# Attention and a feed-forward block on one core: three of five vectors rotated first, all tables on VectorE, and group 0's slots in the order of later groups

### What is the reference?

```python
xn = _layernorm(x, axis=-1)
q, k, v = (xn @ Wq.T), (xn @ Wk.T), (xn @ Wv.T)      # split into heads
q, k = _rms_norm(q, q_norm_w), _rms_norm(k, k_norm_w)
q = q * cos + _rotate_half(q) * sin                  # k likewise; the first row is left as it is
scores = jnp.einsum('bhqd,bhkd->bhqk', q, k)         # k, v repeated for 4 heads
attn = jax.nn.softmax(scores, axis=-1)
out = jnp.einsum('bhqk,bhkd->bhqd', attn, v) @ Wo.T
# feed-forward, for blk in range(3):
y = _qlora_linear(h, ...)                            # 4-bit weights with scales, plus a low-rank term
y = _gelu(_layernorm(y, gamma, beta))
h = _qlora_linear(y, ...) + h
# result: x + out + h
```

### What was edited?

1. The columns of the projections are reordered, so that the two query heads needed last stand first. Rotation 0 on VectorE covers only the other three vectors (`FIRST`, 192 of 320 columns); GpSimd rotates the remaining pair (`SECOND`) after it.
2. The cosine and sine tables are all built by VectorE, ahead of and behind the split of the normalised rows; GpSimd built the wide ones before.
3. In rotation 1 GpSimd stops after the power; the add and the last multiplication are done by VectorE, behind the sixteen maxima of group 0. GpSimd waits for both ahead of rotation 2.
4. The projections of group 2's first two row tiles go to the two score banks in the opening, and the rest move up by one slot. The filler is 6, 3 and 5 matmuls where it was 10, 2, 3 and 6.
5. In group 0 a slot's order is now: scores, a maximum, PV, a maximum, scratch work.

```diff
-MAX_HI = 3
+MAX_HI = 4
-GROUP_0 = {0: [("proj", 2, 1)], 1: [("proj", 2, 2)], 2: [("proj", 2, 3)], 3: [("proj", 3, 0)], 4: [("proj", 3, 1)],
-           5: [("proj", 3, 2)], 6: [("maxrow", 0, 1), ("turn", 1, 0)], 7: [("proj", 3, 3), ("turn", 1, 1)],
-           8: [("turn", 1, 2)], 9: [("xn_turn", 1)], 10: [("lora", 0)], 11: [("lora", 1)], 13: [("turn", 2, 0)],
+GROUP_0 = {0: [("proj", 2, 2)], 1: [("proj", 2, 3)], 2: [("proj", 3, 0)], 3: [("proj", 3, 1)], 4: [("proj", 3, 2)],
+           5: [("proj", 3, 3)], 6: [("maxrow", 0, 1)], 7: [("turn", 1, 0)], 8: [("turn", 1, 1)],
+           9: [("turn", 1, 2)], 10: [("xn_turn", 1), ("lora", 0)], 11: [("lora", 1)], 13: [("turn", 2, 0)],
            14: [("maxrow", 1, 0), ("turn", 2, 1)], 15: [("turn", 2, 2)]}
...
+        FIRST, SECOND = slice(P, NQK), slice(0, P)
...
@ GpSimd
-            pool.wait_ge(tab_in, 16 * 2)
-            pool.wait_ge(xn_tok_ready, 1)
-            for c in range(2):
-                build_table(nc.gpsimd, 0, c)
...
+            pool.wait_ge(rotated_ready, 1)
+            pair = rotated[0][:, :, SECOND]
+            nc.gpsimd.tensor_tensor(pair, raw[0][:, :, SECOND], cos_w[:, :, SECOND], ALU.mult).then_inc(early_pair_step, 1)
...
+            nc.gpsimd.tensor_tensor(pair4, pair4, pair_rs.unsqueeze(3).to_broadcast([P, NT, 2, DH]),
+                                    ALU.mult).then_inc(early_pair_ready, 1)
...
                 nc.gpsimd.tensor_tensor(rms_rs[:], sum_eps[:], minus_half[:], ALU.pow).then_inc(pool_step, 1)
+                if m == 1:
+                    return
...
-            pool.wait_ge(rotated_ready, 1)
             rotate(1, last_two(1), 1, squares_done=True)
             next_xn(1)
             pool.wait_ge(deq, 1)
             nc.gpsimd.tensor_tensor(deq_w, deq_w, scale_rep, ALU.mult).then_inc(deq, 1)
+            pool.wait_ge(pool_step, 6)
+            pool.wait_ge(rotated_ready, 2)
             rotate(2, last_two(2), 0, squares_done=True)
@ TensorE
-            keep_busy(10, score_ps[0][:])
+            keep_busy(6, score_ps[0][:])
             for j in (1, 0):
                 turn_heads(early["turn", 0, j], 0, 0, j)
...
+            pe.wait_ge(w_lo_ready, 3)
+            project_to(score_ps[0], 2, 0).then_inc(early_proj_full, 1)
+            first_max_tile(0)
+            first_max_tile(1)
+            project_to(score_ps[1], 2, 1).then_inc(early_proj_full, 1)
+            first_max_tile(2)
+            first_max_tile(3)
+            keep_busy(3, pv_ps[1][:])
             first_max_row(0)
             first_max_tile(4)
             first_max_tile(5)
-            keep_busy(6, score_ps[1][:])
+            pe.wait_ge(early_pair_ready, 1)
+            for t in range(NT):
+                last = nc.tensor.transpose(pv_ps[1][:, t * P:(t + 1) * P], rotated[0][:, t, SECOND], ident[:])
+            last.then_inc(early_turn_full, 1)
+            pe.wait_ge(first_row_read, 1)
+            keep_busy(5, pv_ps[0][:])
...
             for s in range(SLOTS):
                 score_tile(0, 0, s)
+                tiles = GROUP_0_MAX.get(s, [])
+                for m, tile in tiles[0:1]:
+                    group_0_max(m, tile)
+                if s >= NT:
+                    pv_tile(s // NT - 1, 0, s // NT - 1, s % NT)
+                    for m, tile in tiles[1:]:
+                        group_0_max(m, tile)
                 for use in GROUP_0.get(s, []):
...
-                if s >= NT:
-                    pv_tile(s // NT - 1, 0, s // NT - 1, s % NT)
@ VectorE
             split_w(0)
+            dve.wait_ge(tab_in, 16 * 2)
+            build_table(nc.vector, 0, 0)
+            build_table(nc.vector, 1, 0)
             split_xn(0, full(dve, early["xn_turn", 0])[:])
-            dve.wait_ge(tab_in, 16 * 2)
-            for c in range(2):
-                build_table(nc.vector, 1, c)
+            build_table(nc.vector, 0, 1)
+            build_table(nc.vector, 1, 1)
             split_w(1)
-            split_w(2)
             rotate_0()
-            sum_squares(1, 1)
-            split_w(3)
             for s in range(NT):
                 reduce_max(0, s)
             split(early["turn", 0, 1], 0, 0, 1)
             split(early["turn", 0, 0], 0, 0, 0)
+            sum_squares(1, 1)
             reduce_max(0, 4)
             reduce_max(0, 5)
+            split_w(3)
...
             for s in range(12, 16):
                 reduce_max(0, s)
+            dve.wait_ge(pool_step, 5)
+            nc.vector.tensor_tensor(rotated[1][:], rotated[1][:], crossed[:], ALU.add).then_inc(pool_step, 1)
+            dve.wait_ge(pool_step, 6)
+            d3 = rotated[1][:].rearrange("p t (j d) -> p (t j) d", d=DH)
+            nc.vector.tensor_tensor(d3, d3, rms_rs[:].unsqueeze(2).to_broadcast([P, NT * NV, DH]),
+                                    ALU.mult).then_inc(rotated_ready, 1)
```

More of the change, by code:

```diff
@@ L51 @@
 MAX_TWICE_1 = (5, 6, 7)
-MAX_HI = 3
-GROUP_0 = {0: [("proj", 2, 1)], 1: [("proj", 2, 2)], 2: [("proj", 2, 3)], 3: [("proj", 3, 0)], 4: [("proj", 3, 1)],
-           5: [("proj", 3, 2)], 6: [("maxrow", 0, 1), ("turn", 1, 0)], 7: [("proj", 3, 3), ("turn", 1, 1)],
-           8: [("turn", 1, 2)], 9: [("xn_turn", 1)], 10: [("lora", 0)], 11: [("lora", 1)], 13: [("turn", 2, 0)],
+MAX_HI = 4
+GROUP_0 = {0: [("proj", 2, 2)], 1: [("proj", 2, 3)], 2: [("proj", 3, 0)], 3: [("proj", 3, 1)], 4: [("proj", 3, 2)],
+           5: [("proj", 3, 3)], 6: [("maxrow", 0, 1)], 7: [("turn", 1, 0)], 8: [("turn", 1, 1)],
+           9: [("turn", 1, 2)], 10: [("xn_turn", 1), ("lora", 0)], 11: [("lora", 1)], 13: [("turn", 2, 0)],
            14: [("maxrow", 1, 0), ("turn", 2, 1)], 15: [("turn", 2, 2)]}
 GROUP_0_MAX = {0: [(0, 6), (0, 7)], 2: [(0, 8), (0, 9)], 3: [(0, 10), (0, 11)], 4: [(0, 12), (0, 13)],
-               5: [(0, 14), (0, 15)], 8: [(1, 0), (1, 1)], 9: [(1, 2)], 10: [(1, 3)], 11: [(1, 4), (1, 5)],
+               5: [(0, 14), (0, 15)], 9: [(1, 0), (1, 1)], 10: [(1, 2), (1, 3)], 11: [(1, 4), (1, 5)],
                12: [(1, 6), (1, 7)], 13: [(1, 8)], 14: [(1, 9), (1, 10)], 15: [(1, 11), (1, 12)]}
@@ L231, in attention_ffn @@
         early_rms = sem("early_rms")
+        early_pair_step = sem("early_pair_step")
+        early_pair_ready = sem("early_pair_ready")
+        early_proj_full = sem("early_proj_full")
+        early_proj_read = sem("early_proj_read")
         early_turn_full = sem("early_turn_full")
@@ L281, in attention_ffn @@
         EARLY = [("xn_turn", 0)] + [("proj", g, t) for g in range(2) for t in range(NT)]
-        EARLY += [("proj", 2, 0), ("turn", 0, 1), ("turn", 0, 0)]
+        EARLY += [("turn", 0, 1), ("turn", 0, 0)]
         EARLY += [use for s in range(SLOTS) for use in GROUP_0.get(s, [])]
@@ L332, in attention_ffn @@
         ALL = slice(None)
+        FIRST, SECOND = slice(P, NQK), slice(0, P)
+        NF = NV - 2
+        second_cells = slice(NT * NF, NT * NV)
         block = ctx.enter_context(nc.Block())
@@ L377, in _ @@
             copy_hi(0, 0)
+            place_first(0, max_first[:])
             copy_hi(0, 1)
-            place_first(0, max_first[:])
             place_first(1, max_row[0][0:NT, :])
@@ L443, in _, with early_power @@
             layernorm_power(1, 1, slice(0, NT))
-            pool.wait_ge(tab_in, 16 * 2)
-            pool.wait_ge(xn_tok_ready, 1)
-            for c in range(2):
-                build_table(nc.gpsimd, 0, c)
-            for part in range(2):
-                cells = slice(part * 2 * NV, (part + 1) * 2 * NV)
+            def early_power(part, cells, done):
                 pool.wait_ge(early_half, part + 1)
                 nc.gpsimd.tensor_tensor(early_rs[:, cells], early_sum_eps[:, cells], minus_half[:, cells],
-                                        ALU.pow).then_inc(early_rms, 1)
+                                        ALU.pow).then_inc(done, 1)
+            for part in range(2):
+                early_power(part, slice(part * 2 * NF, (part + 1) * 2 * NF), early_rms)
             pool.wait_ge(tables_set, 4)
+            for t in (NT - 2, NT - 1):
+                read(pool, early["proj", 0, t])
+            pool.wait_ge(rotated_ready, 1)
+            pair = rotated[0][:, :, SECOND]
+            nc.gpsimd.tensor_tensor(pair, raw[0][:, :, SECOND], cos_w[:, :, SECOND], ALU.mult).then_inc(early_pair_step, 1)
+            for s in range(2):
+                nc.gpsimd.tensor_tensor(halves(crossed[:])[:, :, 0:2, s, :], halves(raw[0][:])[:, :, 0:2, 1 - s, :],
+                                        halves(sin_w[:])[:, :, 0:2, s, :], ALU.mult).then_inc(early_pair_step, 1)
+            pool.wait_ge(early_pair_step, 3)
+            nc.gpsimd.tensor_tensor(pair, pair, crossed[:, :, SECOND], ALU.add).then_inc(early_pair_step, 1)
+            early_power(2, second_cells, early_pair_step)
+            pool.wait_ge(early_pair_step, 5)
+            pair4 = pair.rearrange("p t (j d) -> p t j d", d=DH)
+            pair_rs = early_rs[:, second_cells].rearrange("p (t j) -> p t j", j=2)
```

(75 more changed lines are left out.)

### What does the profiler show before the change?

The page is one execution under the profiler, slowest core; times in us unless marked ns, Lnnn a source line. Parts: engine busy times, 40 slices in busy tenths (PEclk is TensorE's granted clock), DMA queues, the critical chain, the costliest instruction groups (busy, mean ns, idle before and its releaser), DMA issues.

```text
span 562.1 us, 9765 instructions
## 1 busy us (share of the span) xinstructions
PE 545.5 (97%) x3708; PEld 490.1 (87%) x3708; DVE 382.5 (68%) x780; ACT 323.5 (58%) x624; POOL 284.2 (51%) x172
## 2 busy tenths in 40 slices
PE   3799999999999999999999999999999999999998
PEld 2567889898999989899899989999899998889897
DVE  6985897677766776766666677666667766665423
ACT  4657557576575737557554755757465564636341
POOL 4799918648093562918457390845729093000000
PEclk9989999999999999999999999999999999999999
DMA  7021210100010000100001000100001010010000
GB/s 210 19 59 39 57 37 2 21 20 19 20 37 21 3 19 20 39 21 13 17 11 39 20 20 20 20 25 15 20 19 39 20 21 17 3 39 1 21 1 19
DMA packets 11166, 15.25 MB, mean 27 GB/s; under 512 B 1424, under 2 KB 8368, under 8 KB 11120
## 3 DMA queue, kind: packets, MB, share of 16 engines
q1 hardware_dynamic: 11120, 14.63, 11.3%
HBM read 5.05 MB, written 1.05 MB: 11 GB/s over the span
## 4 chain that ended last, share of the span: by engine, by line
PE 93%; DVE 3%; ACT 2%; issue 1%; DMA 0%; POOL 0%; DVEq 0%; POOLq 0%
PE pv_ps L782 37%; PE score_ps L768 11%; PE score_ps L769 10%; PE max_ps L723 10%; PE scratch_ps L696 8%; PE scratch_ps L702 2%; PE scratch_ps L899 2%; PE scratch_ps L910 2%; PE scratch_ps L704 2%; PE scratch_ps L703 2%; PE scratch_ps L803 1%; PE scratch_ps L804 1%; PE scratch_ps L805 1%; PE max_ps L731 1%; PE score_ps L811 1%
## 5 line engine op out<-in xcount | busy, mean ns | idle before, releaser
L782 PEld LDWEIGHTS pv_ps<-v_one,probs 128*128 128x128 f32 x2016 | 264.0, 191 | 22.2 <-issue 1.3
L782 PE MATMUL pv_ps<-v_one,probs 128*128 128x65 f32 x2016 | 252.5, 268 | 0.0
L1021 DVE TENSOR_REDUCE neg_max<-max_ps 128x1 f32<-128x512 f32 x256 | 173.1, 685 | 70.6 <-PE max_ps L723 64.8
L558 ACT ACTIVATE probs<-score_ps 128x512 f32<-128x512 f32 x256 | 152.3, 595 | 118.8 <-PE score_ps L769 114.9
L768 PE MATMUL score_ps<-q_split,k_hi 128*128 128x512 f32 x256 | 121.0, 472 | 0.0
L769 PE MATMUL score_ps<-q_hi,k_lo 65*128 65x512 f32 x256 | 101.3, 396 | 0.0
L723 PE MATMUL max_ps<-k_hi,q_split 128*128 128x512 f32 x237 | 94.4, 401 | 0.9 <-DVE neg_max L1021 0.8
L463 POOL TENSOR_TENSOR rotated<-raw 128x1280 f32<-128x1280 f32 x12 | 28.3, 2361 | 108.5 <-ACT v_one L524 108.5
L1014 DVE TENSOR_TENSOR q_split<-scratch_ps,q_hi 64x512 fp32r<-64x512 f32 x62 | 42.7, 689 | 19.8 <-ACT q_hi L538 19.3
L723 PEld LDWEIGHTS max_ps<-k_hi,q_split 128*128 128x128 f32 x237 | 44.7, 190 | 12.1 <-DVE neg_max L1021 2.3
L471 POOL TENSOR_TENSOR rms_rs<-sum_eps,minus_half 128x20 f32<-128x20 f32 x15 | 53.2, 3544 | 1.2
(11 more groups left out here) (136 smaller groups left out, 667.6 us busy)
## 6 DMA issues: line engine op xcount, KB each, us to landing
q_split<-q_hi SPq DMA_DIRECT2D x32, 256.0 KB, 3.0
out_tok<-x SPq DMA_DIRECT2D x5, 256.0 KB, 3.3
out<-out_tok SPq DMA_DIRECT2D x3, 256.0 KB, 3.6
xn_t<-w_proj SPq DMA_DIRECT2D x1, 576.0 KB, 5.9
h<-x SPq DMA_DIRECT2D x2, 256.0 KB, 3.2
o_tok<-wo SPq DMA_DIRECT2D x1, 512.0 KB, 3.4
q_hi<-max_row SPq DMA_DIRECT2D x31, 4.0 KB
o_tok<-qweights SPq DMA_DIRECT2D x1, 384.0 KB, 5.3
```

The costliest lines, as they stand in the source:

```text
L558: nc.scalar.activation(probs[s // NT % 2][:, s % NT, :], score_ps[s % 2][:], ACT.Exp).then_inc(exp_done, 1)
L782: last = nc.tensor.matmul(pv_ps[hd % 2][:, c * 65:(c + 1) * 65], probs[hd % 2][:, kc, c * P:(c + 1) * P], v_one[slot][:, kc, :], start=(kc ...
L1021: nc.vector.tensor_reduce(neg_max[slot][:, s:s + 1], max_ps[s % 2][:], AX.X, ALU.max, negate=True).then_inc(max_done, 1)
```

### What were the times without the change?

| what | value |
|---|---|
| time, median of 3 | 563.64 us |
| the profiled execution's own time | 563.88 us |
| its span | 562.1 us |
| TensorE matmul busy | 545.5 us, 97% |
| VectorE busy | 382.5 us, 68% |
| ScalarE busy | 323.5 us, 58% |
| GpSimd busy | 284.2 us, 51% |
| TensorE in the chain that ended last | 93% |

### What was predicted before the run?

TensorE was taken to bound the kernel from about 65 us to the end. 563.64, less 0.4 for passing the turn of vectors 3 sooner, plus 2.3 for the slower clock, gave 565.5 us, range 562.2 to 567.0.

### What happened to the run time?

The edit cost 4.4% of the run time.

The changed kernel takes 588.75 us (median of 4 runs, 587.08 to 590.67), against 563.54 us before on the same chip: 1.0442 times as long, 95% interval 1.0403 to 1.048. It is 25 us slower. Its profiled execution took 588.58 us, with a span of 586.8 us where the one before had 562.1 us.

The account below looks back on a forecast made before the run.

Parts of the forecast that it names:

- The earlier start: Opening: VectorE rotates 192 of 320 columns, done near 18 us; heads turned near 19.2, first scores some 3.5 us earlier.
- The last of group 0's maxima: Head group 0 on VectorE: the last maxima end at 41.1 us, against 44.3 before, with the sum of squares among them.
- The moved passes: Rotation 1's last two passes, on VectorE behind the maxima: 1.5 us each, to 44.1; GpSimd's rotations 2-3 then 30.03 us.
- The turn of vectors 3: First turn of vectors 3: TensorE arrives near 70.5 us, idles about 3.6, passes only 0.4 us sooner than before.
- The clock: After the idle at the turn of vectors 3: slower level for some 5 us, costing about 2.3 us.
- The prediction's way to not slower: Maxima end 2 us earlier than expected, TensorE's idle shrinks below 2 us and the clock holds: 561.3 us.

### Why was the prediction wrong?

The main cause of the 25 us is TensorE's clock. The change put VectorE's sum of squares (1.40 us) and weight split (2.51 us) between the first eight maxima, so TensorE waited 1.19 and 2.19 us in slots 0 and 1; near 31 us, between these waits, its clock fell to 1.2 GHz, and it stayed there to 89 us, although TensorE was busy with hardly a gap from 34.2 us on. Slots 2 to 13 took 52.7 us against 28.5 before. The number that shows it: with filler matmuls (matmuls whose results are not used) put into these waits and into one more in slot 9, all other work and order unchanged, the clock was 1.00 from 35 us on and the kernel took 569.5 us, 1.0075 times the time before, where the change alone had taken 588.75 us, 1.0442 times.

Point by point:

- The earlier start. The prediction had VectorE done with the three vectors near 18 us, the heads turned near 19.2 and the first scores 3.5 us earlier. Measured: 18.2, 18.90, and 4.4 us earlier. The mechanism was right and the size a little low.
- The last of group 0's maxima. The prediction put the end of the last of the sixteen at 41.1 us, with the sum of squares as the only work that it names among them. Measured: 52.7. This step failed first: it did not follow who waits for these maxima, and the weight split, which it does not name, took 2.60 us from start to end beside GpSimd's multiplication (28.49 to 31.40 us). The eighth maximum was done at 34.2 us, only 0.6 us before the 34.8 of the kernel before, so 3.8 of the 4.4 us won were gone by slot 2. The rest of this miss is the clock: from the eighth maximum to the last it took 18.5 us, and 9.5 before, with TensorE's part at the lower level.
- The moved passes. The prediction has two passes at 1.5 us on VectorE, and 30.03 us from the start of rotation 2 to the end of rotation 3 on GpSimd. Measured: 1.48 and 1.49 us, and 30.4 us. These prices held.
- The turn of vectors 3 (group 3's, which rotation 3 makes) as the place where the time is set. The prediction had TensorE arrive near 70.5 us and idle for 3.6 until rotation 3 was done. In the changed kernel rotation 3 ended at 86.1 us and TensorE came at 99.3, so there was no idle time there. With the clock held by filler the wait does exist, but it was 0.68 us.
- The clock. The prediction saw that an idle time could bring on the lower level, but put it in the wrong place (the turn of vectors 3, not slots 0 and 1) and gave it some 5 us and a cost of 2.3. It was low for some 58 us, and about 20 of the 25 us are its cost, as that much came back with the filler. This is the step that made the miss large. The prediction gives no source for its 5 us; the nearest case is the opening of the kernel before, where the clock was low from 29.1 to 32.5 us. But there six dense filler matmuls (28.88 to 31.65 us) ran in that stretch, and in the changed kernel no filler stands behind the waits. With twelve such matmuls added in slot 2 the clock fell at 36.0 us, before them, and was up again at 39.4, within them (37.01 to 41.13 us).
- The prediction's way to not slower, with the maxima ending 2 us earlier, the clock holding and 561.3 us: it did not come, and with the clock held the changed kernel was still 0.75% slower than before.

Two parts of the change each bring a low stretch by themselves. With the sum of squares and the split put back ahead of the maxima and the row statistics behind the eighth, the waits in slots 0 and 1 were gone and the kernel took 576.68 us. The larger part of what was left began in slot 9: the new slot order puts a maximum 0.7 us behind the turn that it needs, TensorE waited 1.67 us for ScalarE's rounding, and the clock was low from 55 to 79 us. And the two instructions moved alone in the kernel before cost about 10 us (576.41 us, ratio 1.0177), without any other part of the change.

What stays open: why the slots' own work brings the clock back in slot 7 in one kernel and only in slots 13 to 15 in others, with TensorE busy in each; and why the clock falls behind a wait in one execution and holds behind the same wait in another, so that the share of each single wait is argued from where the falls stand, and not shown.

### What carries over to other kernels?

Where TensorE bounds a kernel, a short wait is not priced by its length: read the granted clock behind it, and what ended the low stretch the last time, before giving it a cost. If a change makes another engine late at the start of a dense stretch, look for the first place where TensorE will stand still, not only for the last. Filler in the gaps shows the price of the clock apart from that of the wait; but it takes its own time where the engine comes late, so what is left with it is no clean price of the wait.

### What did the runs show of the hardware?

- TensorE at 1.2 GHz can be busy without a gap and stay there: 44.7 of 44.7 us busy from 43.8 to 88.5 us, granted clock 0.50. The Trainium skill, "TensorE: Matmul & The Clock Gate", Part 1, says that the lower level is the default and that activity releases it. The run with twelve dense matmuls, which had the clock back in 3.4 us, agrees with that; the 44.7 us, busy by the records, do not, and the measurement decides.
- A fall can come well behind the wait: behind the same wait of 1.67 us in slot 9 the clock fell 0.8, 2.5 and 2.6 us after its end, in three kernels that have it without filler.
- The length of a wait does not tell whether the clock falls. Behind one of 1.19 us in the changed kernel it fell; behind one of 1.20 us at the same place, in the run with twelve matmuls added later, and one of 1.26 us, with the old slot order, the granted clock stayed at 1.00. Six of the traces share TensorE's program up to 24 us, with a wait of 0.78 us near 21 us: in three the clock fell near 24 us, some 2.6 us behind that wait, and in three it held there. So one trace of a kernel does not tell what a wait costs in the next execution.
- A VectorE operation with both inputs in SBUF can last as long as GpSimd's beside it: the weight split took 2.60 us inside GpSimd's multiplication and 0.55 us in its absence, and 2.38 us in the kernel before with the split moved, beside a multiplication of 2.94 us. The Trainium skill, "SBUF — State Buffer", "Who interferes with whom", says that a VectorE instruction with two SBUF inputs contends with a GpSimd instruction that reads SBUF, and that issue order decides which of the two blocks; the traces agree, as the split started later and ended 0.4 us behind the multiplication each time.
